# Scores from four 32-row strips, the softmax inverse on ScalarE, and two weight halves moved in front of the routed stages

### Which function is being tuned?

```python
def attention(q, k, v, mask):                      # layers 1 and 3
    qh, kh, vh = heads(q @ Wq + bq), heads(k @ Wk + bk), heads(v @ Wv + bv)
    score = einsum('bhqd,bhkd->bhqk', qh, kh) / sqrt(16)
    attn = softmax(where(mask, score, LOW), axis=-1)
    return join(einsum('bhqk,bhkd->bhqd', attn, vh)) @ Wo + bo

def routed(x):                                     # layer 0; 2 and 3 with other gates and a capacity
    probs = softmax(x @ Wr + br)
    idx, gate = argmax(probs), max(probs)
    y = act(x @ W1[idx] + b1[idx]) @ W2[idx] + b2[idx]
    return y * gate

x = x + tanh(g_xattn[l]) * attention(layernorm(x), ctx, ctx, mask)
x = x + tanh(g_ffn[l]) * routed(layernorm(x))
```

### What does the change do?

In the two attentions, a product of a tile's scores takes 32 rows of the contraction (two heads) in place of 64 (four heads), so that there are four products of 128 columns for each half in place of two of 256. They go to the upper halves of banks 0 to 3. Queries use the lower half of bank 0, so the wait for the masking of the scores before moves from the scores to the queries. The inverse of the denominators is no longer a VectorE reciprocal but two ScalarE operations, the natural logarithm and then the exponential of its negative. At the start, the second query comes behind the last group's transposes.

In front of the routed stages, ScalarE makes the high parts of the third and fourth weight pieces behind its copies of the logits, and VectorE makes their low parts behind the indices, not between the mask and the ranks.

```diff
-STRIPS = 2
+STRIPS = 4
-        TURN_BANK = {1: (6, 0, 6, 0), 2: (6, 3, 6, 3), 6: (6, 3, 6, 3)}
+        TURN_BANK = {1: ((6, 7), (0, 1)), 2: ((6, 7), (4, 5)), 6: ((6, 7), (4, 5))}
...
# TensorE, attention
-                def query(i):
+                def query(i, first=False):
+                    if not first:
+                        pe.wait_ge(m_min, base + i)
...
-                            last = mm(ps[:, 1 + r, c * D:(c + 1) * D], qt[d, 0, c, :],
+                            last = mm(ps[:, r, D + c * P:D + (c + 1) * P], qt[d, 0, c, :],
                                       kblk[d, i // TB, c, r * SP_HEADS:(r + 1) * SP_HEADS, :], True, True)
...
                     if ahead:
                         query(i + 2)
                     else:
+                        pe.wait_ge(m_min, base + NT)
                         fill(0, 6)
...
-                query(0)
+                query(0, True)
                 turn_group(n, 2)
                 scores(0, True)
+                turn_group(n, 3)
                 query(1)
-                turn_group(n, 3)
                 scores(1)
...
# ScalarE, attention
+                def inverse(i):
+                    act.wait_ge(m_av, base + i + 1)
+                    act.activation(rden[:, :, :], ps[:, 6, D:2 * D].rearrange("p (c t) -> p c t", c=KD), ACT.Ln).then_inc(m_ln, 1)
+                    act.wait_ge(m_ln, base + i + 1)
+                    act.activation(rden[:, :, :], rden[:, :, :], ACT.Exp, scale=-1.0).then_inc(m_rs, 1)
...
                     if more:
                         exps(i + 1, 1 - j)
+                    inverse(i)
...
# ScalarE, in front of a routed stage (layer 0 alike)
-                    for q in range(1, 4):
-                        weights_upper(0, 0, q)
+                    weights_upper(0, 0, 1)
...
                     copy_logits(layer, n, NG - 1)
+                for q in range(2, 4):
+                    weights_upper(0, 0, q)
...
# VectorE, attention
                 def heads(i):
-                    dve.wait_ge(m_av, base + i + 1)
-                    dve.reciprocal(rden[:, :, :], ps[:, 5, D:2 * D].rearrange("p (c t) -> p c t", c=KD)).then_inc(m_rs, 1)
                     dve.wait_ge(m_rs, base + i + 1)
-                    dve.tensor_tensor(ot[:, :, :], ps[:, 5, 0:D].rearrange("p (c t) -> p c t", c=KD), rden[:, :, :], ALU.mult).then_inc(m_ot, 1)
+                    dve.tensor_tensor(ot[:, :, :], ps[:, 6, 0:D].rearrange("p (c t) -> p c t", c=KD), rden[:, :, :], ALU.mult).then_inc(m_ot, 1)
...
# VectorE, in front of a routed stage
                     chosen = (mask_b[:, :, :],)
-                meanwhile()
                 rank = ps[:, 5, 0:NT * E].rearrange("p (t e) -> p t e", t=NT)
...
                 weights_lower(0, 1)
-                route(layer, nth, n, lambda: weights_lower(2, 3))
+                route(layer, nth, n)
+                weights_lower(2, 3)
                 weigh(layer, nth)
```

More of the change, by code:

```diff
@@ L237, in build @@
             sem(f"m_{n}") for n in ("kv", "kt", "kblk", "q", "qt", "s", "min", "max", "sub", "exp"))
-        m_ptr, m_pt, m_av, m_rs, m_ot, m_proj, m_bo = (
-            sem(f"m_{n}") for n in ("ptr", "pt", "av", "rs", "ot", "proj", "bo"))
+        m_ptr, m_pt, m_av, m_ln, m_rs, m_ot, m_proj, m_bo = (
+            sem(f"m_{n}") for n in ("ptr", "pt", "av", "ln", "rs", "ot", "proj", "bo"))
         m_tab = sem("m_tab")
@@ L703, in turn_group @@
             def turn_group(n, g):
-                bank = TURN_BANK[n][g]
+                banks = TURN_BANK[n][g % 2]
                 pe.wait_ge(ln_done, NT * n + GROUP * (g + 1))
@@ L709, in turn_group @@
                     for k in range(KD):
-                        last = pe.transpose(ps[:, bank + k, t * P:(t + 1) * P],
+                        last = pe.transpose(ps[:, banks[k], t * P:(t + 1) * P],
                                             lnx[:, g * GROUP + t, k * P:(k + 1) * P], ident[:, :])
@@ L869, in turn_probs @@
                     for q in range(PAIRS):
-                        last = pe.transpose(ps[:, 3 + q // 4, (q % 4) * P:(q % 4 + 1) * P], sc[:, j, 2 * q:2 * q + 2, :], ident[:, :])
+                        last = pe.transpose(ps[:, 4 + q // 4, (q % 4) * P:(q % 4 + 1) * P], sc[:, j, 2 * q:2 * q + 2, :], ident[:, :])
                     last.then_inc(m_ptr, 1)
@@ L879, in values @@
                                 rows = slice(j * VC, (j + 1) * VC)
-                                last = mm(ps[rows, 5, at + c * P:at + (c + 1) * P], hones[:, :, :] if w is None else w[:, j, :], pt[:, q, :], True, True)
+                                last = mm(ps[rows, 6, at + c * P:at + (c + 1) * P], hones[:, :, :] if w is None else w[:, j, :], pt[:, q, :], True, True)
                     last.then_inc(m_av, 1)
@@ L1293, in copy_group @@
                 act.wait_ge(tr_done, NG * n + g + 1)
-                act.activation(xT[:, :, g * GT:(g + 1) * GT], ps[:, TURN_BANK[n][g]:TURN_BANK[n][g] + 2, :], ACT.Copy).then_inc(xt_done, 1)
+                low, high = TURN_BANK[n][g % 2]
+                act.activation(xT[:, :, g * GT:(g + 1) * GT], ps[:, low:high + 1, :], ACT.Copy).then_inc(xt_done, 1)
             def group_rstd(j, g):
@@ L1383, in probs @@
                     for half in range(2):
-                        act.activation(pt[:, half * 4:(half + 1) * 4, :], ps[:, 3 + half, :].rearrange("p (q t) -> p q t", q=4),
+                        act.activation(pt[:, half * 4:(half + 1) * 4, :], ps[:, 4 + half, :].rearrange("p (q t) -> p q t", q=4),
                                        ACT.Copy).then_inc(m_pt, 1)
+                def inverse(i):
[3 more added lines that the diff above has]
+                    act.activation(rden[:, :, :], rden[:, :, :], ACT.Exp, scale=-1.0).then_inc(m_rs, 1)
                 def step(i, j, queries=True, more=True):
@@ L1396, in mha @@
                 copy_group(n, 2)
+                copy_group(n, 3)
                 query(1)
-                copy_group(n, 3)
                 exps(0, 0)
@@ L1520, in moe @@
                     copy_logits(layer, n, 0)
-                    weights_upper(0, 0, 2)
                     copy_group(n, 2)
@@ L1526, in moe @@
                     copy_logits(layer, n, 3)
-                    weights_upper(0, 0, 3)
                 else:
@@ L1798, in bound @@
                     row_ = i // TB if layer == 1 else i
-                    dve.tensor_tensor(sc[:, j, :, :], ps[:, 1:3, :].rearrange("p c (h s) -> p (c h) s", h=HC),
-                                      bmask[:, bass.ds(row_, 1), :].to_broadcast([P, H, S2]), ALU.min).then_inc(m_min, 1)
+                    dve.tensor_tensor(sc[:, j, :, :].rearrange("p (r h) s -> p r h s", r=STRIPS),
+                                      ps[:, 0:STRIPS, D:2 * D].rearrange("p r (h s) -> p r h s", s=S2),
+                                      bmask[:, bass.ds(row_, 1), :].unsqueeze(1).to_broadcast([P, STRIPS, KD * SP_HEADS, S2]), ALU.min).then_inc(m_min, 1)
                 def maxima(i, j):
@@ L2000, in first_rows_of_items, with route @@
                 return r_count[:, :]
-            def route(layer, nth, n, meanwhile):
+            def route(layer, nth, n):
                 logits = ps[:, LOGIT_BANK[n], :].rearrange("p (t e) -> p t e", t=NT)[:, :, 0:E]
```

### Where does the old version spend its time?

The page is one execution under the profiler, slowest core; times in us unless marked ns, Lnnn a source line. Parts: engine busy times, 40 slices in busy tenths (PEclk is TensorE's granted clock), DMA queues, the critical chain, the costliest instruction groups (busy, mean ns, idle before and its releaser), DMA issues.

```text
span 2031.1 us, 34550 instructions
## 1 busy us (share of the span) xinstructions
PE 1882.9 (93%) x11374; PEld 1577.2 (78%) x11374; DVE 1473.8 (73%) x2436; ACT 1058.5 (52%) x1915; POOL 714.0 (35%) x735
## 2 busy tenths in 40 slices
PE   7889996998999999999999999999998995997993
PEld 4679996776888888888888888888767995776993
DVE  4867776898777777777777777777765664896664
ACT  4347774445545555555554555555434772442771
POOL 3013342354543543543534434434002232342331
PEclk8999998999999999999999999999979998999997
DMA  4056663000100000000000000041105443003554
GB/s 122 1 163 184 192 193 107 2 2 32 32 16 31 31 15 31 30 16 31 22 25 31 15 31 31 15 143 38 44 1 167 150 123 107 1 2 107 170 143 138
DMA packets 113577, 138.93 MB, mean 68 GB/s; under 512 B 15332, under 2 KB 101606, under 8 KB 113504
## 3 DMA queue, kind: packets, MB, share of 16 engines
q1 hardware_dynamic: 105952, 121.70, 19.5%
q0 software_dynamic: 7552, 16.24, 2.7%
HBM read 117.22 MB, written 24.90 MB: 70 GB/s over the span
## 4 chain that ended last, share of the span: by engine, by line
PE 74%; DVE 15%; issue 4%; ACT 4%; DMA 2%; DVEq 1%; SPq 0%; ACTq 0%; POOL 0%; POOLq 0%; another core or an unknown queue 0%
PE ps L677 39%; PE ps L933 10%; PE ps L934 10%; PE ps L935 10%; DVE rden L1808 2%; PE ps L684 2%; DVE sc L1799 2%; ACT ps L1554 1%; DVE bn L1672 1%; DVE xs L1759 1%; ACT wsplit L1515 1%; PE ps L1133 1%; DVE lnx L1661 1%; PE ps L1092 1%; DVE wsplit L2126 1%
## 5 line engine op out<-in xcount | busy, mean ns | idle before, releaser
L677 PE MATMUL ps<-h_hi,wsplit 128*128 128x512 f32 (+3 forms) x2016 | 589.7, 350 | 1.8 <-DVE xT L1893 1.3
L677 PEld LDWEIGHTS ps<-h_hi,wsplit 128*128 128x128 f32 x2016 | 367.4, 188 | 48.4 <-DVE xT L1893 1.7
L677 PE MATMUL ps<-h_lo,wsplit 128*128 128x512 f32 (+3 forms) x1008 | 352.5, 350 | 0.0
L563 POOL TENSOR_TENSOR wsplit<-wraw,zero 128x256 fp32r<-128x256 f32 (+2 forms) x160 | 151.5, 964 | 500.0 <-PE ps L935 410.6
L1436 ACT ACTIVATE lnx<-ps 128x512 f32<-128x512 f32 x384 | 229.8, 599 | 107.2 <-PE ps L935 63.6
L677 PE MATMUL ps<-xTh,wsplit 128*128 128x256 f32 (+2 forms) x992 | 256.3, 312 | 15.4 <-DVE h_lo L2107 12.5
L1893 DVE TENSOR_TENSOR xT<-xT,ps 128x1024 f32<-128x1024 f32 x124 | 151.5, 1222 | 122.0 <-PE ps L677 122.0
L2107 DVE TENSOR_TENSOR h_lo<-ps,h_hi 128x256 fp32r<-128x256 f32 (+2 forms) x248 | 117.6, 474 | 154.2 <-ACT h_hi L1558 141.2
L1449 ACT ACTIVATE h_hi<-ps 128x512 fp32r<-128x512 f32 x256 | 152.7, 596 | 146.5 <-PE ps L677 145.2
L1445 ACT ACTIVATE h_act<-h_act 128x512 f32<-128x512 f32 x192 | 120.8, 629 | 207.5 <-DVE h_act L1871 207.4
L1880 DVE TENSOR_TENSOR ps<-h_act,ps 128x512 f32<-128x512 f32 x256 | 177.5, 693 | 44.9 <-PE ps L935 30.9
(11 more groups left out here) (288 smaller groups left out, 3676.0 us busy)
## 6 DMA issues: line engine op xcount, KB each, us to landing
wraw<-in_L_w SPq DMA_DIRECT2D x124, 512.0 KB, 3.6
wraw<-in_L_ffn_Wg SPq DMA_DIRECT2D x32, 256.0 KB, 2.7
wraw<-in_L_ffn_Wu SPq DMA_DIRECT2D x32, 256.0 KB, 3.0
wraw<-in_L_ffn_Wd SPq DMA_DIRECT2D x32, 256.0 KB, 3.6
x_tok<-lnx SPq DMA_DIRECT2D x12, 512.0 KB, 3.9
lnx<-y_tok SPq DMA_DIRECT2D x12, 512.0 KB, 6.1
y_tok<-lnx SPq DMA_DIRECT2D x3, 2048.0 KB, 13.9
wat<-in_attn SPq DMA_DIRECT2D x16, 256.0 KB, 4.8
```

The lines of the kernel that those rows point to most:

```text
L563: return pool.tensor_tensor(out_, in_, zero[:, :].to_broadcast(shape), ALU.add)
L677: return pe.matmul(out_, lhsT, rhs, start=start, stop=stop)
```

### How long did it take before?

| | us |
|---|---|
| median of 3 runs | 2023.76 (2023.22 to 2023.78) |
| profiled execution | 2032.88 |
| span of its records | 2031.1 |

### What happened to the run time?

Change in run time: -0.73%.

| | before | after |
|---|---|---|
| median, us | 2023.77 (2023.22 to 2025.64, 4 runs) | 2008.93 (2008.40 to 2009.80, 4 runs) |
| profiled execution, us | 2032.88 | 2009.07 |
| span of its records, us | 2031.1 | 2007.3 |

The ratio is 0.9927, interval 0.9911 to 0.9943: faster by 14.8 us (0.7%), less than half of the 32 us that were forecast, and outside the range of 1984 to 2006 us.

A forecast was written before the change was run, and what follows sets the result against it. VectorE was taken to bound the attention steps, with TensorE the new limit at 4.4 to 4.5 us. 2023.8 us less 26 for the attentions and 5.5 for routing gave about 1992 us, range 1984 to 2006.

The forecast's parts named there:

- VectorE bounds a step, and the reciprocal is worth moving: Attention steps: VectorE limits at about 5.2 us a step; without the 1.75 us reciprocal it has about 3.5 us.
- The queries' new wait for the masking: Attention steps: the wait of 1.21 us should just fit under output and values.
- TensorE's own step would be 4.4 to 4.5 us: Attention steps: TensorE, the new limit, loses a 0.60 us wait and perhaps 0.3 us of scores.
- The last steps would save 2.7 us in each attention: End of each attention: three reciprocals of 1.77 us on the chain become about 0.85 each.
- What an attention gains, it keeps: Both attentions: their 26 us were subtracted in full from the total, with no loss counted behind them.
- The routing part would save 5.5 us: Routed stages: weight pieces, low halves and layer 0's copies, less 1.5 us for weight loads, save 5.5 us.
- moving the low halves: Between mask and ranks: 2.27 us leaves, less about 0.8 us for the ranks' product; 1.5 us per stage.
- The three pieces on ScalarE in layer 3: Before layer 3's routed stage: three weight pieces take 2.84 us on the chain; two leave, saving 1.9 us.
- The 0.5 us for layer 0's copies: Layer 0: a gain of 0.5 us added to the routing sum for its copies.
- The collision of loads and gathers would cost 1.5 us in all: Routed stages: 1.5 us taken back for weight loads that start while the first tokens are gathered.
- the forecast of 26 us for the attentions: Both attentions: about 0.8 us a step over 13 steps, 10.5 us each, plus 2.7 us at each end.
- the way to the other side: Slower case: step grows to some 5.4 us, gathers lose 3 us; about 2029 us; chance of slower 0.03.

### Why was the prediction wrong in size: the attentions gave two thirds of their share, and the routing part lost time?

The change made the kernel faster by 14.8 us (2023.77 to 2008.93 us) where 32 were forecast. What made it faster is the two attentions alone: with only their part of the change the kernel took 2005.16 us, 16.9 us below the kernel before beside it, and with the reciprocal back on VectorE, the strips and the routing part kept, it took 2025.83 us, no gain at all. The routing part took some of the gain back, for the most part because weight loads ran into the gather of the first tokens.

**VectorE bounds a step, and the reciprocal is worth moving.** Right. VectorE was busy 52.1 of 53 us (ten steps) before and 35.1 of 47 us after, and the inverse on ScalarE (0.38 and 0.42 us, forecast 0.4 each) delayed neither the next query's copy nor the scores. The queries' new wait for the masking didn't hold TensorE up within the steps. But neither half of the attention part does much alone. The inverse without the strips takes an attention from 78.05 to 74.68 us, the strips without the inverse to 77.79, and both together to 69.72. The reciprocal moved leaves TensorE as the limit at 5.10 us a step, close to the 5.3 us of a step before; only the shorter scores then bring 4.69.

**TensorE's own step would be 4.4 to 4.5 us.** Wrong: 4.69. I took the whole 0.60 us by which the weight load of the output product was late as time that would come back. The load waits for its operand, but the array was still working on the scores for 0.33 us of that, and the products themselves idled 0.20 us or less in the same steps. The busy row that I quoted had the right number: TensorE was busy 51.2 of 53 us, so only 0.18 us of each step was idle. The scores were mis-sized the other way, 0.4 us a step saved (1.06 to 0.66 us) and not 0.3. In the Trainium skill, "TensorE: Matmul & The Clock Gate", section "Measured speedup vs the span model", four matmuls of 512 columns in separate groups of 32 rows are given as 3.07 times as fast as one after the other; this case goes from two groups to four and gets 1.06 / 0.66 = 1.6 times, so it agrees that they overlap and falls short of twice.

**The last steps would save 2.7 us in each attention.** About 1.6. Reciprocals stood on the chain there, 1.77 us each, but once they shrink, twelve filler products a step (0.76 + 0.66 us) end later than the inverse, and a step falls from 4.48 to 4.17 us, not to 3.6. Only the last inverse, with nothing beside it, gives its full 0.9 us. The chain at the end of layer 1's attention, in the second trace of the kernel before and then in the changed kernel:

```profile
444.62 1.77 DVE rden L1808
```

```profile
437.15 0.76 PE ps L684 x6
...
438.78 0.66 PE ps L684 x6
```

The start of each attention, for which I had counted nothing, gave about 1.6 us: the first product with the inverse comes that much sooner after the routed stage ahead.

**What an attention gains, it keeps.** Not in layer 1. Behind that attention stands the norm of the next stage, and beside it GpSimd prepares weights. In a second trace of the kernel before, the norm of eight tiles takes 4.31 us on the chain; with only the attention part changed, that of four takes 5.05:

```profile
453.90 4.31 DVE lnx L1661 x8
458.26 1.91 PE ps L695 x8
```

```profile
443.92 5.05 DVE lnx L1672 x4
...
449.01 3.69 PE ps L695 x16
```

While GpSimd runs, a tile takes VectorE 5.05 / 4 = 1.26 us on average, and after that some 0.33. One by one, the second to fourth tiles take 2.44, 1.12 and 1.42 us, and each ends within 0.2 us of the end of a GpSimd instruction (2.41, 1.09 and 1.26 us long). The longest pair:

```profile
444.01 2.41 POOL L587 TENSOR_TENSOR wsplit<-wraw,wsplit 128x1024 fp32r<-128x1024 f32 x1
```

```profile
444.13 2.44 DVE L1672 TENSOR_SCALAR lnx<-xs,mv,st_rstd 128x256 f32<-128x256 f32 x1
```

GpSimd ends 5.1 us behind the attention's last product with the inverse before the change and 7.5 us behind it in every kernel with the inverse on ScalarE. Its weights take 13.3 us in all of them, and the end of the attention that runs beside them got 2.4 us shorter. So they now overlap the norm for 2.4 us longer, and about 2.5 us of the 10 us gained are given back: from that product to the first product of the next stage it is 11.4 us in the second trace of the kernel before and 13.9 with only the attention part changed. The Trainium skill, "SBUF — State Buffer", section "Who interferes with whom", says that VectorE's tensor_scalar in a mode that uses both ports and a GpSimd operation exclude each other for a whole instruction; the trace agrees, with 2.44 us beside GpSimd's 2.41 against 0.33 us from one to the next without it. No run here took GpSimd's work away to prove it.

**The routing part would save 5.5 us.** Wrong in its sign: it costs 3.8 us, 2005.16 us without it and 2008.93 with it (about 2 us if each is set against the kernel before as measured beside it). Each stage was to gain 1.5 us by moving the low halves (2.27 us) from between mask and ranks. It gained 0.5 and 0.6 us in layers 0 and 2 and 1.4 us in layer 3. In the first two, TensorE had 24 filler products queued ahead of the ranks' product, which ran until 0.7 us (layer 0) and 1.0 us (layer 2) after the mask; they cost nothing while VectorE was busy with the low halves, and became the wait once it wasn't. The three pieces on ScalarE in layer 3 gave 1.07 us and not 1.9: once they were gone, the norm (2.57 us for eight tiles) and the transposes stood on the chain in their place. The 0.5 us for layer 0's copies don't show: with their high parts late or early, its mask ends at 114.9 to 115.8 us of the span in every trace.

**The collision of loads and gathers would cost 1.5 us in all.** This is the main miss: it costs 7.2 us (1.45, 4.27 and 1.51 us in the three stages, from the indices to the first copy of the transposed tokens, against the kernel with only the attention part changed). A weight buffer is free for the next load once its low part is made. Moved behind the indices, the low parts free two buffers at the very time at which GpSimd issues the first gathers, and weight loads of 512 KB each, in layer 2 with the next attention's weights behind them, run in front of and between the gathered rows. In layer 2 the tokens are in 10.0 us after the indices (1539.74 - 1529.71) and not 6.4 (1543.33 - 1536.90). TensorE stands 5.87 us of that with nothing left to do, and its granted clock is 0.50 (the lower level, 1.2 GHz) from 1539.7 to 1543.3 us, where six transposes take 1.54 us and not 0.89:

```profile
1533.00:1539.70 6.70, 0.87 (x8) 0.53 (x6) 0.00 (x0) 0.00 (x0) 4.10 (x5) 0.82 1.09 362
1539.70:1543.30 3.60, 3.56 (x16) 2.60 (x16) 0.96 (x1) 0.81 (x1) 0.93 (x1) 0.50 0.32 104
```

(the changed kernel; window and its length in us, then busy us and instructions of TensorE's matmuls and weight loads, VectorE, ScalarE and GpSimd, then granted clock, DMA share and GB/s). Two runs show it. With the loads held until the first tokens were transposed, and all else as changed, layer 2's gather went from 11.61 back to 7.40 us and the kernel took 2004.43 us, although the held loads then met the second expert's gather, for which TensorE stood 1.8 us. With only the low parts put back in front of the ranks, so that the loads came early again, it went to 7.28 us and the kernel took 2004.18. The Trainium skill, "DMA: Bandwidth & Descriptors", section "Issuing engines are not separate DMA queues", says that transfers interleave on the same 16 engines whichever engine issued them; the trace agrees, as the loads come from SyncE and the gathers from GpSimd, and the stretch reads 362 GB/s.

So the forecast of 26 us for the attentions became about 17 (16.9 by the medians, 17.9 by the spans), and the 5.5 us of the routing part became a loss of 3.8. I had named gathers that lose 3 us to the loads as part of the way to the other side; that half of it came true, and more; the step that grows to 5.4 us did not come.

### What carries over to other kernels?

Before a busy engine is relieved, take the next engine's busy time per step from the same row: that is the floor, and an operand wait shown at a weight load need not be idle time of the array (here 0.60 us of it with 0.20 us or less of idle time). Work that frees a buffer is also what starts the next transfer; when it is moved, ask what will then be in flight at the new place, above all ahead of a small gather that everything waits for. Filler products on TensorE are sized to a wait; when the wait gets shorter they have to be cut, or they become it.

### What did the runs show of the hardware that I had not expected?

- Sixteen product instructions over 32 rows (128 columns) take 0.66 us up to the next product where eight over 64 rows (256 columns) take 1.06, though the weight loads alone read 0.54 and 0.73 us.
- A gather of three times 128 rows that meets 512 KB loads stood on the chain with 6.29 us against 2.78 without them.
- A VectorE tensor_scalar of 256 columns took 2.44, 1.12 and 1.42 us beside GpSimd instructions of 2.41, 1.09 and 1.26 us, and came every 0.33 us without them.
